# A fused layer on eight cores: attention's filler matmuls handed out in quarters of an output instead of halves

## The chip, the cores and the metric

One Trainium2 chip, all eight cores, one launch. The metric is the device time in microseconds of the slowest core. TensorE (PE) does the matmuls, VectorE (DVE) and ScalarE (ACT) read its results out of eight PSUM banks, GpSimd (POOL) and SyncE (SP) issue the DMAs.

## The reference

Four sequences of 2048 tokens, width 2048, 16 heads of 128. Cut to what matters:

```python
x = X + attn(layernorm(X))          # causal, scale 128**-0.25 on Q and on K
x = x + ffn(layernorm(x))           # silu(x@Wg.T) * (x@Wu.T) @ Wd.T, integer weights minus 128, row scales

def attn(X):
    Q = (X @ Wq.T + bq) * scale; K = (X @ Wk.T + bk) * scale; V = X @ Wv.T + bv
    P = softmax(where(causal, Q @ K.T, -inf))
    return (P @ V) @ Wo.T + bo
```

## The kernel before, in words

**Two roles.** Two cores share one sequence. The even core owns the first nine tiles of 128 tokens (`ROLES[0]`), the odd core the last seven, which look back at all sixteen (`ROLES[1]`). Each computes K and V for all tokens that its own queries see. In the odd role one head of K is 4 outputs of 512 columns, one head of Q 2 outputs of 448, and V comes in blocks of four heads, 16 outputs a block. Each such output is 16 matmuls that accumulate in one PSUM bank.

**Slots.** Attention on the odd core runs over 16 heads of 7 slots, one query tile a slot, the widest first (2048 keys, then 1920, down to 1280). In slot k, PE runs in this order: `pe_s` (scores of slot k into banks 0 to 3), filler of place 0, transposes of the first 8 blocks of the probabilities of slot k-1 (part 0, `pe_tr`), filler of place 1, transposes of the other 2 to 8 blocks (part 1), and in the first two slots of a head the product with V of the head before (`pe_av`). DVE takes the row maxima of slot k (`dve_max`, L616), copies part 0 out of bank 4 (`dve_copy_p`, L644), scales the probabilities of slot k once the exponentials are there (`dve_scale`, L628), and copies part 1. ACT does the exponentials of slot k (L892), and only then empties the banks of the filler outputs that end in slot k (`act_proj`, L879, L882, L885).

**Waits.** The scores of slot k+1 wait for the exponentials of slot k. Part 1's transposes wait for the copy of part 0, as both use bank 4. Filler outputs alternate between banks 6 and 7, so the first matmul of an output waits until the output two before it has been emptied.

**Filler.** `fill_b` makes the list. In head h it is K and Q of head h+1 and a share of V (`vshare`: 4 outputs in heads 0 and 5 to 12, 3 in heads 1 to 4, none in 13 and 14), in head 15 the first of four column blocks of the output projection for heads 0 to 13 (`("o", 0, tt)`, 14 matmuls an output, L1049). Each output is cut into two halves of 8 (7) matmuls, and the list of halves is spread over the places: 14 in a head, 13 in heads 13 and 14, 17 in head 15:

```python
units = [(f, half) for f in fs for half in range(2)]
for pos in range(npos):
    k = h * self.ns + pos // 2
    out[k][pos % 2] += units[pos * len(units) // npos:(pos + 1) * len(units) // npos]
```

**Beside it.** Once the last Q output is done (slot 104, place 0), SP loads the residual into `xa` in four pieces. When the last has landed, POOL adds the bias to the second piece (`add_bo`, L497) on SBUF, which takes 6.99 us. After attention PE does the rest of the output projection (L1132) and the whole FFN.

Of the kernel before, what the change touches and what calls it, by code (L numbers as in the profile page):

```python
# [25 lines left out]
OH = 14  # L26
# [3 lines left out]
class Role:  # L30
# [93 lines left out]
    def fill_b(self):  # L124

        out = [[[], []] for _ in range(self.nslot + 2)]
        vs = [("v", b, i) for b in range(1, 4) for i in range(self.nt)]
        for h in range(H):
            if h < H - 1:
                fs = [("k", h + 1, p) for p in range(self.kp)] + [("q", h + 1, p) for p in range(self.qp)]  # L130
                n = self.vshare[h]
                fs, vs = fs + vs[:n], vs[n:]

                npos = 2 * self.ns if n else 2 * self.ns - 1
            else:
                fs = [("o", 0, tt) for tt in range(self.no)]
                npos = 2 * self.ns + 3
            units = [(f, half) for f in fs for half in range(2)]
            for pos in range(npos):
                k = h * self.ns + pos // 2  # L140
                out[k][pos % 2] += units[pos * len(units) // npos:(pos + 1) * len(units) // npos]
        return out
# [4 lines left out]

    def ends(self, k, pos):

        return [f for f, half in self.fb[k][pos] if half]  # L150


ROLES = [
# [58 lines left out]
def build_nc():  # L212
# [22 lines left out]
    with ExitStack() as ctx:  # L235
# [65 lines left out]
        def bank(i):  # L301
            return psf[:, i * 512:(i + 1) * 512]
# [677 lines left out]
        def pe_transpose_tile(t, m, i):  # L980
            t.wait_ge(ln_nm, i + 1)
            for half in range(2):
                if i:
                    t.wait_ge(ln_ev, 2 * (i - 1) + half + 1)
                for c in range(8):
                    mm = t.transpose(bank16(4 + half)[:, c * 128:(c + 1) * 128],  # L986
                                     m.pb[i % 2][:, (half * 8 + c) * 128:(half * 8 + c + 1) * 128], IDT.ap())
                mm.then_inc(ln_tr, 1)

        def pe_proj_half(t, r, m, f, half):  # L990
            kind, h, part = f
            n = r.pj[f]
            if half == 0:
                if n >= 2:
                    t.wait_ge(pj_ev, n - 1)
                if kind == "k":
                    if part == 0:
                        t.wait_ge(wkl, 16 * (h + 1))
                    if h == 0:
                        t.wait_ge(ln_ev, 2 * (part + 1) * r.kw // 128)  # L1000
                elif kind == "q":
                    if part == 0:
                        t.wait_ge(wql, 16 * (h + 1))
                    if h == 0:
                        t.wait_ge(ln_ev, 2 * (r.first + -(-(part + 1) * r.qw // 128)))
                else:
                    if h == 0:
                        t.wait_ge(ln_ev, 2 * (part + 1))
            pe_proj_chunks(t, r, m, f, 8 * half, 8 * half + 8)

        def pe_proj_chunks(t, r, m, f, ca, cb):
            kind, h, part = f
            n = r.pj[f]
            for c in range(ca, cb):
                if kind == "k":
                    out = bank(6 + n % 2)[:, 0:r.kw]
                    lhs = m.wk[:, c * 128:(c + 1) * 128]
                    c0 = c * r.all + part * r.kw
                    rhs = m.h1[:, c0:c0 + r.kw]
                elif kind == "q":  # L1020
                    out = bank(6 + n % 2)[:, 0:r.qw]
                    lhs = m.wq[:, c * 128:(c + 1) * 128]
                    c0 = c * r.all + r.first * 128 + part * r.qw
                    rhs = m.h1[:, c0:c0 + r.qw]
                else:
                    if part == 0 and c % 4 == 0:
                        t.wait_ge(wvl[c // 4], 16 * (h + 1))
                    out = bank(6 + n % 2)
                    c0 = c * r.all + part * 128
                    lhs = m.h1[:, c0:c0 + 128]  # L1030
                    rhs = m.wv[:, c * 512:(c + 1) * 512]
                mm = t.matmul(out, lhs, rhs, start=(c == 0), stop=(c == NCH - 1))  # L1032
            if cb == NCH:
                mm.then_inc(pj_mm, 1)

        def pe_o_part_half(t, r, m, tt, half):
            n = r.npj + tt
            if half == 0:
                if tt == 0:
                    t.wait_ge(wol[0], 16)  # L1040
                    t.wait_ge(av_ev, max(i for (h, _), i in r.avn.items() if h < OH) + 1)

                if tt < 2:
                    t.wait_ge(pj_ev, n - 1)
                else:
                    t.wait_ge(o_ev, tt - 1)
            for c in range(OH // 2 * half, OH // 2 * (half + 1)):
                c0 = c * r.own + tt * 128
                mm = t.matmul(bank(6 + n % 2), m.at[:, c0:c0 + 128], m.wo[0][:, c * 512:(c + 1) * 512],  # L1049
                              start=(c == 0), stop=(c == OH - 1))  # L1050
            if half:
                mm.then_inc(o_mm, 1)

        def pe_fill(t, r, m, units):
            for f, half in units:
                if f[0] == "o":
                    pe_o_part_half(t, r, m, f[2], half)
                else:
                    pe_proj_half(t, r, m, f, half)

        def pe_s(t, r, m, k):
            h = k // r.ns
# [175 lines left out]
        def pe_share(t, r, m):  # L1238
            t.wait_ge(c_id, 16)
            pe_transpose_tile(t, m, 0)  # L1240
            pe_transpose_tile(t, m, 1)

            t.wait_ge(ln_ev, 2)
            pe_proj_chunks(t, r, m, ("v", 0, 0), 0, 4)
            t.wait_ge(ln_ev, 4)
            for q in range(4):
                if q:
                    pe_proj_chunks(t, r, m, ("v", 0, 0), 4 * q, 4 * q + 4)
                pe_proj_chunks(t, r, m, ("v", 0, 1), 4 * q, 4 * q + 4)
            for i in range(2, r.nt):  # L1250
                pe_transpose_tile(t, m, i)
                for f in r.fa[i]:
                    pe_proj_half(t, r, m, f, 0)
                    pe_proj_half(t, r, m, f, 1)
            t.wait_ge(c_msk, 16)
            t.wait_ge(ln_ev, 2 * r.nt)
            for k in range(r.nslot + 2):
                if k < r.nslot:
                    pe_s(t, r, m, k)
                for part in range(2):  # L1260
                    pe_fill(t, r, m, r.fb[k][part])
                    if 1 <= k <= r.nslot and part < len(r.t_parts(k - 1)):
                        pe_tr(t, r, m, k - 1, part)
                for h, g in r.avs(k):
                    pe_av(t, r, m, h, g)
            t.wait_ge(av_ev, len(r.avn))
            t.wait_ge(s_ex, r.tb[r.nslot])
            t.wait_ge(p_ev, r.ncopy)
            for n, (dm, tt, _) in enumerate(r.oseq):
                pe_o(t, r, m, n)  # L1270
                if dm == 3 and tt >= 2:
                    pe_transpose_tile(t, m, r.nt + tt - 2)
            pe_plain(t, r, m, 0, 0)
            pe_transpose_tile(t, m, r.nt + r.no - 2)
            pe_plain(t, r, m, 0, 1)
            pe_transpose_tile(t, m, r.nt + r.no - 1)
            for q in range(2, r.nq):
                pe_plain(t, r, m, 0, q)
            for q in range(r.nq):
                pe_plain(t, r, m, 1, q)  # L1280
            for s in range(2, 2 * NSL):
                pe_slab(t, r, m, s)

            early = min(8, r.no)
            for p in range(4):
                for n in range(early):
                    pe_d_part(t, r, m, n, p)
            for n in range(early, 4 * r.no):
                for p in range(4):
                    pe_d_part(t, r, m, n, p)  # L1290
# [31 lines left out]
        def pe_program(t):  # L1322
            with t.If(t.partition_id() % 2 == 0):
                pe_share(t, ROLES[0], first)
            with t.Else():
                pe_share(t, ROLES[1], last)
# [79 lines left out]
```

## Time and profile before

| | |
|---|---|
| median of 3 runs | 1717.8 us (1717.77 to 1841.92) |
| profiled execution | 1718.67 us, span of its slowest core 1716.8 us |
| even cores' spans | 1701.0 to 1704.7 us |
| odd cores' spans | 1714.3 to 1716.8 us |
| PE busy in the span | 1655.0 us (96%) |
| DVE, ACT busy | 1001.5 us (58%), 603.3 us (35%) |
| mean of all scalings L628 | 713 ns |
| attention on core 7 | about 131 to 889 us |

The views show core 7, one of the two slowest, where nothing else is said. In a timeline, times are microseconds from the span's start. A row gives start, duration, engine, line, operation, tiles and count, and in brackets the idle time before it with what ended it. Matmuls overlap in the pipeline, so a row's duration has a tail that the next row covers.

### The profile page before, as it was taken

What the parts mean: (1) busy time and instruction counts of PE and PEld (TensorE: products, weight loads), DVE (VectorE), ACT (ScalarE), POOL (GpSimd) and SP (SyncE); (2) the same over time, 40 slices, a digit from 0 to 9 for tenths busy, and PEclk for the clock granted to TensorE, in tenths of its full rate; (3) what the DMA queues carried; (4) which work ended last, traced back from release to release, by engine and by line L of the source; (5) the groups of instructions that cost most, each with busy time, mean ns of one, the idle gap of its engine ahead of it and who ended that gap; (6) DMA issues with size and microseconds to landing.
All of it is one profiled execution on the core that took longest, in us unless ns stands there. A gap on an engine that the chain in (4) does not pass through costs nothing.

```text
span 1716.8 us, 25938 instructions; the slowest of 8 cores (1701.0 to 1716.8 us)
## 1 busy us (share of the span) xinstructions
PE 1655.0 (96%) x9504; PEld 851.4 (50%) x9504; DVE 1001.5 (58%) x1391; ACT 603.3 (35%) x701; POOL 113.0 (7%) x165
## 2 busy tenths in 40 slices
PE   3999999999999999999879999999999999999998
PEld 1554555555555555555434545555555554444444
DVE  4735555555555555556745668888888886142211
ACT  1544444343333433334310435555555553000000
POOL 0000000000000000000042010000000001000000
PEclk9999999999999999999989999999999999999999
DMA  9624111140112310131564665555555664996720
GB/s 237 196 64 86 25 17 22 25 75 13 26 25 34 66 26 13 25 62 26 138 157 78 206 111 100 100 99 103 99 102 99 99 99 71 199 213 153 177 53 32
DMA packets 39347, 152.37 MB, mean 89 GB/s; under 512 B 4912, under 2 KB 4912, under 8 KB 33712
## 3 DMA queue, kind: packets, MB, share of 16 engines
q0 software_dynamic: 22608, 103.29, 34.6%
q1 hardware_dynamic: 16608, 47.33, 8.3%
q8 instruction: 83, 1.36, 0.3%
q14 instruction: 48, 0.39, 0.1%
HBM read 239.21 MB, written 14.68 MB: 148 GB/s over the span
## 4 chain that ended last, share of the span: by engine, by line
PE 91%; DVE 3%; issue 3%; DMA 1%; ACT 1%; DVEq 0%; POOL 0%; ACTq 0%; SPq 0%; POOLq 0%
PE PS L1032 29%; PE PS L1191 26%; PE PS L1233 15%; PE PS L1108 5%; PE PS L1074 4%; PE PS L1091 4%; PE PS L1132 4%; DVE SM L616 2%; PE PS L1172 1%; DMA AR<-wvp 1%; PE PS L986 1%; ACT AR L892 1%; PE PS L1049 1%; DMA AR<-x 0%; PE PS L1076 0%
## 5 line engine op out<-in xcount | busy, mean ns | idle before, releaser
L1032 PE MATMUL PS<-AR 128*128 128x512 bf16 (+1 forms) x2560 | 580.2, 376 | 7.1 <-ACT AR L871 7.1
L1191 PE MATMUL PS<-AR 128*128 128x448 bf16 x2352 | 445.2, 352 | 1.5 <-DVE AR L837 1.2
L1032 PEld LDWEIGHTS PS<-AR 128*128 128x128 bf16 x2560 | 242.6, 98 | 256.7 <-issue 14.6
L1191 PEld LDWEIGHTS PS<-AR 128*128 128x128 bf16 x2352 | 230.0, 98 | 216.8 <-issue 2.3
L892 ACT ACTIVATE AR<-PS,SM 128x2048 bf16<-128x2048 f32 (+6 forms) x112 | 184.6, 1648 | 310.8 <-DVE SM L616 310.7
L1233 PE MATMUL PS<-AR 128*128 128x512 bf16 x1232 | 266.1, 379 | 0.0
L616 DVE TENSOR_REDUCE SM<-PS 128x1 f32<-128x2048 f32 (+6 forms) x112 | 211.6, 1889 | 90.0 <-PE PS L1076 86.2
L644 DVE COPY AR<-PS 128x1024 bf16<-128x1024 bf16 x224 | 132.1, 590 | 163.2 <-PE PS L1091 162.6
L1233 PEld LDWEIGHTS PS<-AR 128*128 128x128 bf16 x1232 | 120.5, 98 | 145.3
L941 ACT ACTIVATE AR<-AR,SM 128x2048 bf16<-128x2048 bf16 x82 | 159.3, 1993 | 0.0
L1091 PEld LDWEIGHTS PS<-IDT,AR 128*128 128x128 bf16 x1456 | 100.1, 98 | 65.0 <-issue 18.1
L1091 PE MATMUL PS<-IDT,AR 128*128 128x128 bf16 x1456 | 118.7, 220 | 13.6 <-DVE AR L644 13.6
L946 ACT ACTIVATE AR<-PS 128x448 f32<-128x448 f32 x84 | 45.7, 544 | 213.2 <-PE PS L1191 213.2
L779 DVE TENSOR_TENSOR PS<-PS,AR 128x512 f32<-128x512 f32 x28 | 19.6, 698 | 172.6 <-PE PS L1233 172.6
L1074 PE MATMUL PS<-AR 128*128 128x512 bf16 (+3 forms) x400 | 97.4, 361 | 6.7 <-ACT AR L892 5.0
L628 DVE TENSOR_SCALAR AR<-AR,SM 128x2048 bf16<-128x2048 bf16 (+6 forms) x112 | 79.8, 713 | 13.1 <-DVE SM L625 1.4
L1108 PE MATMUL PS<-AR 128*128 128x512 bf16 (+1 forms) x448 | 84.1, 339 | 0.5 <-issue 0.2
L1132 PE MATMUL PS<-AR 128*128 128x512 bf16 x350 | 76.4, 379 | 1.1 <-ACT AR L900 1.1
L885 ACT ACTIVATE AR<-PS 128x512 bf16<-128x512 f32 x64 | 38.1, 595 | 81.4 <-PE PS L1032 81.4
L1108 PEld LDWEIGHTS PS<-AR 128*128 128x128 bf16 x448 | 42.6, 98 | 37.1 <-issue 1.1
L625 DVE RECIPROCAL SM<-SM 128x1 f32<-128x1 f32 x112 | 18.0, 160 | 72.2 <-ACT AR L892 72.2
L1132 PEld LDWEIGHTS PS<-AR 128*128 128x128 bf16 x350 | 34.0, 98 | 41.4 <-issue 1.3
(68 smaller groups left out, 1093.5 us busy)
## 6 DMA issues: line engine op xcount, KB each, us to landing
AR<-wgp POOLq DMA_DIRECT2D x44, 512.0 KB, 6.8
AR<-wup POOLq DMA_DIRECT2D x44, 512.0 KB, 6.7
AR<-x SPq DMA_DIRECT2D x16, 1024.0 KB, 5.6
AR<-wdp POOLq DMA_DIRECT2D x8, 1408.0 KB, 32.5
AR<-wvp POOLq DMA_DIRECT2D x16, 512.0 KB, 9.4
AR<-wkp POOLq DMA_DIRECT2D x16, 512.0 KB, 5.1
AR<-wqp POOLq DMA_DIRECT2D x16, 512.0 KB, 5.2
AR<-wop POOLq DMA_DIRECT2D x4, 2048.0 KB, 14.5
```

What stands on the lines that cost most here:

```text
L616: v.reduce_max(neg_max(k, i), psf[:, c0:c0 + r.width(j)], axis=AX.X, negate=True).then_inc(s_mx, 1)
L628: v.tensor_scalar_mul(p, p, row_rcp(k, i)).then_inc(s_sc, 1)
L644: v.tensor_copy(dst, src).then_inc(p_ev, 1)
L892: a.activation(m.pb[k % 2][:, c0:c0 + w], psf[:, c0:c0 + w], AF.Exp, bias=neg_max(k, i), scale=1.0, accum_out=row_sum(k, i)).then_inc(s_ex, 1)
L941: a.activation(w, w, AF.Identity, bias=sm(41)).then_inc(wr_cv[row], 1)
L1032: mm = t.matmul(out, lhs, rhs, start=(c == 0), stop=(c == NCH - 1))
L1074: t.matmul(psf[:, a0:a1], q, m.kb[h % 2][:, a0 - c0:a1 - c0], start=True, stop=a1 < c1)
L1091: mm = t.transpose(bank16(4)[:, col * 128:(col + 1) * 128], m.pb[k % 2][:, c0 + kt * 128:c0 + (kt + 1) * 128], IDT.ap())
L1108: mm = t.matmul(bank(5)[:, q0:gw], m.vt[h // 4 % 2][:, v0:v0 + 128], m.pt[g][:, kt * gw + q0:(kt + 1) * gw], start=(kt == 0), stop=(kt == ...
L1132: mm = t.matmul(bank(o_bank(n)), m.at[:, c0:c0 + 128], m.wo[dm][:, c * 512:(c + 1) * 512], start=(c == c1), stop=(c == NCH - 1))
L1191: mm = t.matmul(ring(j)[:, 0:r.hw], w[:, c * 128:(c + 1) * 128], h[:, c, :], start=(c == 0), stop=(c == 7))
L1233: mm = t.matmul(ring(j), m.a[k][:, tt * 128:(tt + 1) * 128], m.wd[dm % 2][p][:, (k - k0) * 512:(k - k0 + 1) * 512], start=(k == 0), stop=( ...
```

## The change

`fill_b` cuts each output into four quarters instead of two halves and spreads the quarters over the same places in the same order. A quarter is 4 matmuls of a K, Q or V output, and 3 or 4 of an output-projection one. The waits stay with an output's first matmul and the signal with its last. In the list that results every output still ends in the same slot and place as before, so what DVE and ACT do stays in its order. The prologue's outputs, also issued in quarters now, run back to back as before.

```diff
-            units = [(f, half) for f in fs for half in range(2)]
+            units = [(f, quarter) for f in fs for quarter in range(4)]
...
-        return [f for f, half in self.fb[k][pos] if half]
+        return [f for f, quarter in self.fb[k][pos] if quarter == 3]
...
-        def pe_proj_half(t, r, m, f, half):
+        def pe_proj_quarter(t, r, m, f, quarter):
...
-            if half == 0:
+            if quarter == 0:
...
-            pe_proj_chunks(t, r, m, f, 8 * half, 8 * half + 8)
+            pe_proj_chunks(t, r, m, f, 4 * quarter, 4 * quarter + 4)
...
-        def pe_o_part_half(t, r, m, tt, half):
+        def pe_o_part_quarter(t, r, m, tt, quarter):
...
-            for c in range(OH // 2 * half, OH // 2 * (half + 1)):
+            for c in range(OH * quarter // 4, OH * (quarter + 1) // 4):
...
-            if half:
+            if quarter == 3:
                 mm.then_inc(o_mm, 1)
```

The odd core's filler matmuls in each slot (place 0 + place 1), counted from the two lists:

```
head (slots)        halves                                   quarters
0, 5 to 12 (7)      8+8* 16+8 16+8 16+8 8+16 8+16 8+16       8+12 12+12 12+12 12+8 12+12 12+12 12+12
1 to 4 (7)          8+8 8+16 8+8 16+8 8+8 16+8 8+16          8+12 8+12 8+12 12+8 12+8 12+8 12+12
13, 14 (7)          0+8 8+8 8+8 8+8 8+8 8+8 8+0              4+8 8+8 8+8 4+8 8+8 8+8 8+0
15 (9)              0+7 7+7 7+0 7+7 7+7 7+0 7+7 7+7 7+0      3+7 4+7 7+3 7+7 4+7 7+3 7+7 4+7 7+0
* the third slot of such a head: halves k.2 | k.3 k.3, quarters k.2 k.3 k.3 | k.3 k.3 q.0
```

## Rows read from the trace of the kernel before

**Rows 1.** Spans and granted TensorE clock of the cores.

```profile
core 2: 1704.7 us, clock 0.997
...
core 7: 1716.8 us, clock 0.996
```

**Rows 2.** Stretches of core 7: length, then each engine's busy time, PEclk, DMA.

```profile
360.00:758.00 398.00, 396.81 (x2521) 211.98 (x2520) 217.83 (x283) 155.35 (x210) 13.21 (x25) 1.00 0.20 34
758.00:890.00 132.00, 116.66 (x761) 62.65 (x761) 84.07 (x112) 47.09 (x62) 10.99 (x9) 0.97 0.40 100
```

**Rows 3.** What PE waited for, whole span: us in total, times, longest.

```profile
PE PS L1091 <- DVE AR L644: 10.7, 8, 3.2
...
PE PS L1074 <- ACT AR L892: 5.0, 5, 2.5
```

**Rows 4.** PE timeline, first and second slot of head 0.

```profile
131.42 3.62 PE L1032 MATMUL PS<-AR 128*128 128x512 bf16 x16
137.56 1.76 PE L1074 MATMUL PS<-AR 128*128 128x512 bf16 x4 [2.52 <-ACT AR L892]
```

**Rows 5.** PE timeline, third slot of a head with four V outputs.

```profile
623.03 0.92 PE L1074 MATMUL PS<-AR 128*128 128x512 bf16 x4
...
623.84 3.62 PE L1032 MATMUL PS<-AR 128*128 128x512 bf16 x16
...
627.74 1.89 PE L1032 MATMUL PS<-AR 128*128 128x512 bf16 x8
```

**Rows 6.** ACT timeline, same slot: the first filler bank is emptied.

```profile
627.98 0.68 ACT L879 ACTIVATE AR<-PS,BKS 128x512 bf16<-128x512 f32 x1
```

**Rows 7.** PE timeline of core 0, filler of place 1 in two slots.

```profile
522.37 2.76 PE L1032 MATMUL PS<-AR 128*128 128x384 bf16 x16
...
531.93 3.06 PE L1032 MATMUL PS<-AR 128*128 128x384 bf16 x16
```

**Rows 8.** ACT timeline of core 0, same slot.

```profile
532.80 0.59 ACT L879 ACTIVATE AR<-PS,BKS 128x384 bf16<-128x384 f32 x1
```

**Rows 9.** PE timeline, head 4 (three V outputs), ends of its third and fifth slot.

```profile
245.49 0.55 PE L1091 MATMUL PS<-IDT,AR 128*128 128x128 bf16 x7
245.97 0.86 PE L1074 MATMUL PS<-AR 128*128 128x512 bf16 x4
...
256.44 0.44 PE L1091 MATMUL PS<-IDT,AR 128*128 128x128 bf16 x5
256.86 0.75 PE L1074 MATMUL PS<-AR 128*128 128x512 bf16 x3
```

**Rows 10.** PE timeline, head 13, first and fourth slot.

```profile
757.43 0.27 PE L1091 MATMUL PS<-IDT,AR 128*128 128x128 bf16 x2 [0.97 <-DVE AR L644]
...
777.90 0.50 PE L1091 MATMUL PS<-IDT,AR 128*128 128x128 bf16 x6
778.47 0.81 PE L1074 MATMUL PS<-AR 128*128 128x512 bf16 x3
```

**Rows 11.** PE timeline, head 15: part 1 of its second slot, and after the last scores.

```profile
844.07 0.61 PE L1091 MATMUL PS<-IDT,AR 128*128 128x128 bf16 x8
...
878.09 1.01 PE L1091 MATMUL PS<-IDT,AR 128*128 128x128 bf16 x8 [3.17 <-DVE AR L644]
```

**Rows 12.** DVE timeline, head 15.

```profile
842.95 0.68 DVE L644 COPY AR<-PS 128x1024 bf16<-128x1024 bf16 x1
...
873.38 4.30 DVE L628 TENSOR_SCALAR AR<-AR,SM 128x1280 bf16<-128x1280 bf16 x1
```

**Rows 13.** POOL timeline, head 15.

```profile
870.33 6.99 POOL L497 TENSOR_TENSOR AR<-AR 128x3584 f32<-128x3584 f32 x1
```

**Rows 14.** Two short stretches of core 7, columns as in Rows 2.

```profile
138.00:140.00 2.00, 2.00 (x7) 0.80 (x6) 1.01 (x2) 0.00 (x0) 0.00 (x0) 0.50 1.01 154
...
868.00:870.00 2.00, 2.00 (x8) 0.87 (x6) 1.92 (x3) 0.00 (x0) 0.74 (x2) 0.50 0.03 10
```

**Rows 15.** What PE waited for on core 0, 131 to 600 us.

```profile
PE PS L1032 <- ACT AR L879: 12.9, 9, 1.4
```

More of the change, by code:

```diff
@@ L1034, in pe_proj_chunks @@
                 mm.then_inc(pj_mm, 1)
-        def pe_o_part_half(t, r, m, tt, half):
+        def pe_o_part_quarter(t, r, m, tt, quarter):
             n = r.npj + tt
-            if half == 0:
+            if quarter == 0:
                 if tt == 0:
@@ L1050, in pe_o_part_half @@
                               start=(c == 0), stop=(c == OH - 1))
-            if half:
+            if quarter == 3:
                 mm.then_inc(o_mm, 1)
         def pe_fill(t, r, m, units):
-            for f, half in units:
+            for f, quarter in units:
                 if f[0] == "o":
-                    pe_o_part_half(t, r, m, f[2], half)
+                    pe_o_part_quarter(t, r, m, f[2], quarter)
                 else:
-                    pe_proj_half(t, r, m, f, half)
+                    pe_proj_quarter(t, r, m, f, quarter)
         def pe_s(t, r, m, k):
@@ L1252, in pe_share @@
                 for f in r.fa[i]:
-                    pe_proj_half(t, r, m, f, 0)
-                    pe_proj_half(t, r, m, f, 1)
+                    for quarter in range(4):
+                        pe_proj_quarter(t, r, m, f, quarter)
             t.wait_ge(c_msk, 16)
```

## The prediction

> **What bounds the kernel now.** I read the spans of the cores first: the odd cores set the time, and the slowest even core of the other role ends 12.1 us earlier [rows 1]. So what the quarters do to the even cores counts only beyond 12 us, and I follow core 7. The table of stretches comes next: in heads 5 to 12 PE is busy 396.81 of 398 us, in heads 13 to 15 it is busy 116.66 of 132 us at a mean clock of 0.97 [rows 2]. Filler can't be handed out better where PE is never idle; what there is to win lies in the last three heads, about 15 us, and in the first slots. The list of PE's waits names two kinds inside attention: part 1's transposes on DVE's copy of part 0, and the scores on the exponentials [rows 3]. Then the PE timeline, slot by slot, beside the counts of filler matmuls ahead of the rows.
>
> **The rule that I use for a slot.** A slot is as long as the longer of two things: PE's own work, or the chain scores, row maximum, exponentials, next scores. A matmul moved out of a slot shortens it only if PE's work was the longer one; a matmul moved in costs nothing only if PE stood idle at that point. So moving filler saves time only if it leaves a PE-bound slot and enters an idle one. The numbers of matmuls, waits and signals stay the same. A 512-wide matmul costs 0.216 us: a run of 16 took 3.62 us and one of 8 took 1.89 us, and the difference over 8 is 0.216 [rows 5].
>
> **Head 0.** Its first slot has no transposes, so 16 matmuls end near 134.9 us, and PE then stands 2.52 us by the record until the scores of slot 1 at 137.56 [rows 4]. The quarters put 4 more there: 4 x 0.216 = 0.86 us inside the idle time. They come out of the third and fourth slot of the head, where PE is the bound. **-0.86 us.** Cover: the exponentials there also wait for a table, so they can't come earlier; nothing is next late, as PE is then 1.7 us early instead of 2.5.
>
> **Heads 1 to 4** (three V outputs). Halves give slots of 16 and 24 matmuls in turn. Two of the 16-slots end on the chain: the third slot's 7 transposes start at 245.49 and would let the scores start 7 x 0.056 = 0.39 us on, at 245.88, but they start at 245.97; the fifth slot's 5 would give 256.72, and it is 256.86 [rows 9]. (0.056 is the step of a transpose: 0.61 us for 8, 0.55 us for 7 [rows 9, 11].) That is 0.23 us a head. With 20 matmuls in each, PE is the bound in both. The other changes, +4 in the first slot and -4 in the second, fourth and sixth, leave slots in which PE is the bound before and after, so they cancel and only the gaps go. **4 x -0.23 = -0.92 us.**
>
> **Heads 0 and 5 to 12** (four V outputs). Halves already give 24 in nearly each slot. The quarters move 4 from the fourth slot to the first, both PE-bound: nothing. But they make one new wait. With halves the first Q output began in the fourth slot. With quarters its first 4 matmuls stand at the end of the third, behind all the rest of place 1. That output uses the bank of the third K output, which ends at place 0 of the same slot and which ACT empties only after the exponentials of this very slot. The copy there runs from 627.98 for 0.68 us [rows 6], to 628.66, 5.63 us after the scores began at 623.03. PE would be at this matmul at 623.84 + 12 x 0.216 + 0.45 (8 transposes) + 8 x 0.216 = 628.61, 5.58 us after the scores. The time from the end of a copy to PE is read on an even core: 16 narrow matmuls whose ninth needs the bank emptied at 532.80 + 0.59 = 533.39 took 3.06 us, where such a run without a wait took 2.76. A matmul of 384 columns is 0.216 x 384/512 = 0.162, so PE's ninth was due at 531.93 + 8 x 0.162 = 533.23 and went 0.30 later, at 533.53, 0.14 after the copy [rows 7, 8]. So the new wait is 628.66 + 0.14 - 628.61 = 0.19, say 0.2 us. Behind it on PE stand 3 more matmuls, part 1's transposes and the next scores, so it lands on the path in full. Nine heads: **9 x +0.2 = +1.8 us.** Bounds: 0 if the copy comes 0.2 us earlier, and from above the longest wait of this kind in the trace, 1.4 us [rows 15], which times nine is 12.6 us.
>
> **Heads 13 and 14** (no V). Here the halves leave place 0 of the first slot empty and PE waits 0.97 us for DVE [rows 10]. The quarters put 4 matmuls there (0.86 us). DVE's copy is no earlier, as it queues behind the row maximum, so part 1 starts where it did. These 4 come from the fourth slot. There the 6 transposes would free the scores at 777.90 + 0.34 = 778.24, and they start at 778.47 [rows 10]: the chain is the bound by 0.23 us, and taking 0.86 us of PE's work out only makes that idle time 1.1 us. Work moves from one slot that is not PE-bound to another: **0.** What is late next is what was late before. This is the main reason that I expect little: the 13 us of idle time come from heads that have too little filler in all, not from its grain.
>
> **Head 15** (output projection). Its first, third and sixth slot each have an empty place and get 3 matmuls there; the second, fifth and eighth slot give 3 each. Only the second slot was PE-bound. It gives 0.65 us of work, but its part 1, at 844.07 now [rows 11], can't start before DVE's copy, 842.95 + 0.68 = 843.63 [rows 12] + 0.14 = 843.77: -0.3 us. It is not kept. The last big wait, 3.17 us [rows 11], is DVE's scaling of the last slot, which took 4.30 us from 873.38 to 877.68 [rows 12], against a mean of 0.71. POOL's bias addition ran from 870.33 to 877.32 [rows 13]: the scaling ends with it. That addition waits for DMAs issued when the last Q output ended, in slot 104, so being 0.3 us early makes only a longer wait. **0.** The PE matmuls after it are the same 14 and the same products with V.
>
> The Trainium skill (GPSIMD Engine Reference, the table of specifications) says that GpSimd's SBUF interfaces are shared with VectorE and that instructions of DVE in a 2-port mode contend. The rows agree: the scaling, SBUF to SBUF, was held, and by this the 0.3 us is lost; without such a rule the sum would be 0.3 us lower.
>
> **Loads.** K's and Q's weights are issued when the last output of the head before ends, which stays in its place; its end moves by less than 1 us and they are needed a head later: nothing.
>
> **The sum.** -0.86 - 0.92 + 1.8 + 0 + 0 = 0.0 us on a span of 1716.8 us. The profiled execution took 1718.67 us, 0.9 above the median of 1717.8, so I put the change on the median: **1717.8 us**.
>
> **The rivals.**
>
> *The wait for the bank is larger (slower).* One mechanism in one place: the first Q quarter behind ACT's copy of the third K output. It decides from 5.58 us after the scores: each 0.1 us that the copy comes later costs 0.9 us over nine heads. At the 1.4 us of rows 15 the sum is -1.8 + 12.6 = +10.8, **1728.6 us**. For it: ACT is strict in its order, and the margin is negative already. Against: the exponentials don't move, as DVE's maximum starts with the scores in either version. Chance 0.12, most of it for a time below 1722.
>
> *The clock stays up (faster).* Both stretches at 0.50, the 1.2 GHz level, follow idle time: one the 2.52 us in head 0, the other the string of waits before 868 [rows 4, 14]. In the first, the scores took 1.76 us for 4 matmuls where rows 5 have 0.92, about -0.8, and as much again in the filler behind it; after POOL's addition 8 transposes took 1.01 us against 0.61 [rows 11], and with the filler that follows some 1.6 us. If shorter idle times spare both, it is -3.2 us: **1714.6 us**. Against: 1.7 us of idle time remain where 2.52 were, and the second stretch keeps its idle sum. Chance 0.16. The Trainium skill (TensorE: Matmul & The Clock Gate, "A second HAM failure mode: psum-queue depth-cycling") holds that frequent micro-idles between matmul groups make the clock fall and recover; that rule speaks for this rival, and no row here shows which of the two it would be.
>
> *The scaling escapes POOL.* If DVE comes to it 3.05 us earlier, before 870.33, the 3.17 us go: **1714.6 us**. My own steps give 0.3 of the 3.05. Chance 0.05.
>
> *The idle time of the last heads goes after all.* If quarters filled all waits of rows 3 but the 3.17, some 12 us: about **1706 us**, just above the even cores. Against: heads 13 and 14 above. Chance 0.04.
>
> *The even cores become the bound.* The quarters start some of their outputs earlier too, in the slot in which the bank's last user ends; at 1.4 us a wait [rows 15] it takes nine new ones to use up the 12.1 us, and a few more give **1721 us**. Chance 0.03.
>
> **How the numbers follow.** The forecast, 1716 to 1720 us by its bounds (no new wait: -1.8; a wait twice as long: +1.8), has 0.60. The range reaches to the clock and the escape rivals below and to a bank wait of 0.5 us above (-1.8 + 4.5 = +2.7), each with about 1 us for the spread between runs: 1713.8 to 1721.5, some 0.85. A measurement of this kernel can tell about 2%, 34 us, from no change: no case reaches that. Faster 0.01, same 0.98, slower 0.01.
>
> **What would show it.** In the profile after: PE waits on the copy L879 in nine slots, 0.2 us each, at the start of a run of 4 Q matmuls; the wait before the first scores of slot 1 near 1.7 us; heads 1 to 4 each 0.2 us shorter; heads 13 and 14 as long as before, with an idle time near 1.1 us before the fifth scores; the end of attention tied to POOL's addition. Wrong if the wait on L879 is over 0.5 us, if head 13 becomes shorter, or if an even core ends last.

## The result, and the profile after

The changed kernel takes 1710.36 us (median of 7 runs) against 1717.8 us before: ratio 0.9952, 95% interval 0.9940 to 0.9963, so 7.4 us or 0.5% less, a small difference but clear of noise. The forecast was 1717.8 us, the range 1713.8 to 1721.5; the time lies below it. In some runs one die or both show a lower clock and the time is longer; the medians are over all runs, while the ratios, the single runs named and the counts of cores leave those runs or dies out.

The spans of the cores say where the difference is. [Rows 1] has an odd core 12 us behind the even ones; after, all end together, at 1703.5 to 1706.8 us, and an even core is the last:

```profile
core 1: 1703.5 us, clock 0.998
core 2: 1706.8 us, clock 0.997
...
core 5: 1705.7 us, clock 0.997
...
core 7: 1704.3 us, clock 0.998
```

I took from the PE timelines of every odd core the first scores, the last scores (slot 111) and the first matmul of the output projection after attention. (Ranges over the four odd cores; the rows of DVE and POOL count from the last scores.)

```
us                                    before          after
first scores at                       127.0 to 130.5  124.9 to 127.3
first scores to last scores           736.8 to 737.0  735.9 to 736.0
last scores to output projection      22.2 to 25.5    15.2
rest                                  827.3 to 827.4  827.3 to 827.5
DVE's last scaling starts (takes)     +5.9 to +6.0    +4.4 (0.55)
                                      (4.3 to 7.2)
POOL's addition starts                +3.0 to +5.9    +6.0 to +8.8
```

So 7 to 10 us come out of the stretch after the last scores, 1 out of attention, and 2 on average out of the start, where the two kernels issue the same instructions. What is in the 7 us is seen on PE. The first view is the timeline of core 7 after, from a wait in head 15 to the output projection; it answers to [rows 11].

```profile
830.88 0.27 PE L1091 MATMUL PS<-IDT,AR 128*128 128x128 bf16 x2 [0.54 <-DVE AR L644]
...
862.26 1.67 PE L1049 MATMUL PS<-AR 128*128 128x512 bf16 x7
...
867.07 0.61 PE L1091 MATMUL PS<-IDT,AR 128*128 128x128 bf16 x8
867.51 1.67 PE L1049 MATMUL PS<-AR 128*128 128x512 bf16 x7
...
876.88 3.40 PE L1132 MATMUL PS<-AR 128*128 128x512 bf16 x15 [1.14 <-ACT AR L900]
```

The same two places in the kernel before (core 7), beside the last of [rows 11]:

```profile
868.11 3.18 PE L1049 MATMUL PS<-AR 128*128 128x512 bf16 x7
...
889.50 2.75 PE L1132 MATMUL PS<-AR 128*128 128x512 bf16 x12 [1.15 <-ACT AR L900]
```

Seven matmuls took 3.18 us at a granted clock of 0.50 [rows 14] and take 1.67 now; the wait of 3.17 us is gone, and so is the second fall of the clock behind it, which the before kernel shows on each odd core (it begins 10.6 to 11.2 us after the last scores). DVE and POOL after, which answer to [rows 12, 13]:

```profile
866.11 0.55 DVE L628 TENSOR_SCALAR AR<-AR,SM 128x1280 bf16<-128x1280 bf16 x1
```

```profile
867.62 7.01 POOL L497 TENSOR_TENSOR AR<-AR 128x3584 f32<-128x3584 f32 x1
```

The scaling begins 1.5 us ahead of the addition, where it began 3.05 us behind it. It is the rival that I had called "the scaling escapes POOL".

In attention the slot lengths (from one scores to the next, core 7, before / after) can be held against the forecast's steps, head by head:

```
head 0      7.06/7.06 8.46/6.93 6.83/7.12 6.08/5.33 6.40/6.39 6.50/6.50 6.39/6.39
head 4      8.07/8.92 8.73/7.87 5.19/5.96 6.29/5.44 4.60/5.31 6.50/5.64 6.39/6.39
head 6      8.07/8.92 8.73/8.73 6.83/7.03 6.09/5.33 6.39/6.39 6.50/6.50 6.39/6.39
head 13     7.84/7.85 7.01/7.00 5.19/5.19 5.22/5.23 4.88/4.89 4.54/4.54 4.73/4.74
head 15     7.77/7.69 6.57/6.27 5.20/5.20 5.22/5.22 5.48/5.48 5.14/5.15
```

The place with the new bank wait, third slot of a head with four V outputs, PE and ACT after, answering to [rows 5, 6]:

```profile
618.48 2.75 PE L1032 MATMUL PS<-AR 128*128 128x512 bf16 x12
...
621.52 2.95 PE L1032 MATMUL PS<-AR 128*128 128x512 bf16 x12
```

```profile
622.62 0.68 ACT L879 ACTIVATE AR<-PS,BKS 128x512 bf16<-128x512 f32 x1
```

Place 1 holds 8 matmuls of 512 columns and 4 of 448 and should take 2.64 us, 0.11 less than the 2.75 of place 0; it takes 2.95. So PE waits 0.31 us there for the copy that ends at 623.30, too short a wait to have a row of its own. (The note on this slot beside the change has k.2 | k.3 k.3 for the halves; by its own counts, 16 + 8, and by [rows 5] it is k.2 k.3 | k.3.) Head 0's first wait, answering to [rows 4], and the fourth slot of head 13, answering to the last of [rows 10]:

```profile
126.58 4.48 PE L1032 MATMUL PS<-AR 128*128 128x512 bf16 x20
132.72 0.97 PE L1074 MATMUL PS<-AR 128*128 128x512 bf16 x4 [1.66 <-ACT AR L892]
...
773.16 0.81 PE L1074 MATMUL PS<-AR 128*128 128x512 bf16 x3 [0.74 <-ACT AR L892]
```

The first four scores of slot 1 take 0.97 us where they took 1.76: the clock doesn't fall in head 0 either.

### The profile page after: what moved, and what is told of

It reads as the page before. It is cut to its first block, busy times and chain, and to the rows that moved or that the text cites. A ratio compares the mean times of both kernels' runs of the same rounds, so it can differ in the third digit from the quotient of the medians.

```text
span 1706.8 us, 26535 instructions; the slowest of 8 cores (1703.5 to 1706.8 us)
## 1 busy us (share of the span) xinstructions
PE 1625.1 (95%) x9759; PEld 912.6 (53%) x9856; DVE 809.5 (47%) x1474; ACT 523.0 (31%) x782; POOL 118.9 (7%) x165
## 4 chain that ended last, share of the span: by engine, by line
PE 89%; DVE 3%; ACT 3%; issue 3%; DMA 1%; POOL 0%; DVEq 0%; ACTq 0%; SPq 0%; POOLq 0%
PE PS L1191 22%; PE PS L1233 20%; PE PS L1032 18%; PE PS L1184 13%; PE PS L1132 5%; PE PS L1108 2%; DVE SM L616 2%; PE PS L1074 2%; PE PS L1091 2%; PE PS L1172 2%; PE PS L1049 2%; ACT AR L892 1%; DMA AR<-wvp 1%; PE PS L986 1%; ACT AR L900 1%
## 5 line engine op out<-in xcount | busy, mean ns | idle before, releaser
L1032 PE MATMUL PS<-AR 128*128 128x384 bf16 (+1 forms) x2093 | 394.2, 343 | 29.4 <-ACT AR L879 18.2
L1191 PE MATMUL PS<-AR 128*128 128x384 bf16 x2352 | 389.1, 326 | 0.0
L1233 PE MATMUL PS<-AR 128*128 128x512 bf16 x1552 | 340.2, 379 | 1.7
L1191 PEld LDWEIGHTS PS<-AR 128*128 128x128 bf16 x2352 | 230.1, 98 | 152.1
L1032 PEld LDWEIGHTS PS<-AR 128*128 128x128 bf16 x2112 | 202.3, 98 | 190.3 <-issue 42.0
L1233 PEld LDWEIGHTS PS<-AR 128*128 128x128 bf16 x1584 | 155.0, 98 | 186.8
L1184 PE MATMUL PS<-AR 128*128 128x384 bf16 x1344 | 225.3, 326 | 0.0
L1184 PEld LDWEIGHTS PS<-AR 128*128 128x128 bf16 x1344 | 131.5, 98 | 86.9
L644 DVE COPY AR<-PS 128x128 bf16<-128x128 bf16 (+6 forms) x176 | 68.4, 426 | 185.4 <-PE PS L1091 185.2
L892 ACT ACTIVATE AR<-PS,SM 128x1152 bf16<-128x1152 f32 (+2 forms) x144 | 112.5, 790 | 141.8 <-DVE SM L616 141.8
L616 DVE TENSOR_REDUCE SM<-PS 128x1 f32<-128x1152 f32 (+2 forms) x144 | 109.7, 818 | 84.5 <-PE PS L1076 84.5
L1132 PE MATMUL PS<-AR 128*128 128x512 bf16 x440 | 99.1, 384 | 1.7 <-ACT AR L900 1.1
L1132 PEld LDWEIGHTS PS<-AR 128*128 128x128 bf16 x450 | 44.1, 99 | 54.0 <-issue 3.6
L628 DVE TENSOR_SCALAR AR<-AR,SM 128x1152 bf16<-128x1152 bf16 (+2 forms) x144 | 55.7, 387 | 15.8 <-DVE SM L625 0.5
L1091 PE MATMUL PS<-IDT,AR 128*128 128x128 bf16 x720 | 55.9, 219 | 2.0 <-DVE AR L644 2.0
L1091 PEld LDWEIGHTS PS<-IDT,AR 128*128 128x128 bf16 x720 | 48.1, 98 | 18.0 <-issue 2.3
```

The lines of the kernel that those rows point to most:

```text
L616: v.reduce_max(neg_max(k, i), psf[:, c0:c0 + r.width(j)], axis=AX.X, negate=True).then_inc(s_mx, 1)
L628: v.tensor_scalar_mul(p, p, row_rcp(k, i)).then_inc(s_sc, 1)
L644: v.tensor_copy(dst, src).then_inc(p_ev, 1)
L892: a.activation(m.pb[k % 2][:, c0:c0 + w], psf[:, c0:c0 + w], AF.Exp, bias=neg_max(k, i), scale=1.0, accum_out=row_sum(k, i)).then_inc(s_ex, 1)
L1091: mm = t.transpose(bank16(4)[:, col * 128:(col + 1) * 128], m.pb[k % 2][:, c0 + kt * 128:c0 + (kt + 1) * 128], IDT.ap())
L1132: mm = t.matmul(bank(o_bank(n)), m.at[:, c0:c0 + 128], m.wo[dm][:, c * 512:(c + 1) * 512], start=(c == c1), stop=(c == NCH - 1))
```

## The experiments

The theory from this profile: 4 matmuls more in head 0's first slot, and the finer spread in head 15, keep the clock up; the last scaling comes 1.6 us earlier for it, and is done before POOL's addition. The rival: what changed is when the transfers land that the addition waits for, by the odd cores' earlier start or the even cores' 3.3 us longer attention (core 0: 499.0 us from the first to the last scores before, 502.3 after). In these kernels the number of parts became a function of role and head. The edits name its value; each kernel was timed beside the kernel before on the same chip.

```diff
-            units = [(f, half) for f in fs for half in range(2)]
+            n = self.grain(h)
+            units = [(f, (i, n)) for f in fs for i in range(n)]
```

**Quarters on the odd cores only.** `return 4 if self.first else 2`

> Quarters on the odd cores only, halves on the even ones. If each role answers for its own part, the odd cores' attention takes 736 us from the first scores to the last and 15.2 us more to the output projection, their spans are 1703 to 1706 us, and the even cores keep theirs of before: 479.0 us of attention instead of 481.6, spans 1701 to 1704. Time then 1707 to 1708 us. Rival: the odd cores' gain comes from the even cores being later, so that their transfers fall elsewhere; then the odd cores' tail stays at 22 us or over and the time at 1714 to 1718 us.

1716.66 us, ratio 0.9976 (0.9955 to 0.9996), but with two levels: four of its runs lie at 1706.6 to 1708.3 and five at 1716.6 to 1717.6. The profiled run (1706.89 us) is of the first kind and has nearly each number expected: odd spans 1702.1 to 1705.0, 735.6 to 735.9 us of attention, 15.20 us after it, even cores 1701.4 to 1703.5. In runs of the other kind one or two odd cores end at 1714 to 1716 and the others at 1705. So whether a core collides is drawn anew in each run, and the kernel's time is that of the worst of four draws. From here on I count odd cores that end late (over 1711.5 us; in the kernel before the two groups lie near 1705 and 1714.7). In the kernel before it is 170 of 230 (75 of 100, 55 of 72 and 40 of 58 on three chips); here it is 8 of 40.

**Quarters in head 15 alone, odd cores.** `return 4 if self.first and h == H - 1 else 2`

> Halves everywhere but in head 15 of the odd cores. If the large gain comes from how head 15's output projection is spread (shorter idle times, so the clock stays up, so the last scaling on DVE is done before POOL's addition begins), the stretch from the last scores to the output projection falls from 22.2 us to 15.2 by this part alone, while attention before it stays at 737 us: time about 1710 us. Rival: the gain needs the other heads too or was a matter of when the odd cores started; then the tail stays at 22 us and the time at 1717.

1718.17 us, 0.9988 (0.9968 to 1.0007): late are 16 of 32, against 75 of 100 before on this chip. In the profiled run the clock falls in head 0 as before and not in head 15; the scaling is at +4.43 on all four cores. On three the addition begins at +4.75 to +5.25 and the stretch is 15.24 to 15.31 us; on core 5 it begins first, at +3.13, and the stretch is 22.64. Core 5, DVE (here L633 is the scaling), then POOL (L502 the addition):

```profile
869.35 6.05 DVE L633 TENSOR_SCALAR AR<-AR,SM 128x1280 bf16<-128x1280 bf16 x1
```

```profile
868.06 6.99 POOL L502 TENSOR_TENSOR AR<-AR 128x3584 f32<-128x3584 f32 x1
```

The part does what was expected to the clock, not to the time: it makes the escape likelier, one core in two instead of one in four, and that is not enough for the worst of four.

**Quarters everywhere but in head 15 of the odd cores.** `return 2 if self.first and h == H - 1 else 4`

> Quarters everywhere but in head 15 of the odd cores. By the theory that head 15's spread makes the large gain: the tail is 22 us or more again, the granted clock falls to 0.5 before the last slot, attention keeps the 1 us that the quarters gain in heads 0 to 14, the even cores stay at 1705 us, time about 1716. Rival: tail near 15 us and 1709 us.

1709.87 us, 0.9962 (0.9944 to 0.998); late 3 of 40; the stretch is 15.6 us on all four profiled cores. My theory of head 15's spread fell here: its halves lose 0.4 us, no more. The clock fell neither in head 0 nor in head 15.

**Halves, and POOL waits for the scaling.**

```diff
             g.wait_ge(c_bob, 16)
+            g.wait_ge(s_sc, r.tb[r.nslot])
             add_bo(g, r, m, 1)
```

> Halves as before; POOL's first bias addition waits for DVE's last scaling of attention. If the collision of the two is the whole of it, the tail falls from 22.2 us to 15.2 and the time to about 1710. If the collision is a part and the fall of the clock the other, the scaling takes 0.55 us, the clock still falls to 0.5 before the last slot, and the tail is 17 to 18.5 us: time about 1713. If the addition, now later, holds up the output projection, the gain is lost: 1717 or more.

1712.18 us, 0.9963 (0.9949 to 0.9977), late 0 of 24; with this wait no core can collide. The second case: three cores have the fall of the clock, scaling at +5.8 to +6.0, and 17.2 us; core 5 has it in neither head, scaling at +4.43, and 15.55 us. Core 3, PE (L1055 is the output projection's filler, L1138 its rest), where the fall and not the collision is left:

```profile
866.08 3.10 PE L1055 MATMUL PS<-AR 128*128 128x512 bf16 x7
...
872.90 0.61 PE L1097 MATMUL PS<-IDT,AR 128*128 128x128 bf16 x8
...
882.71 1.46 PE L1138 MATMUL PS<-AR 128*128 128x512 bf16 x6 [1.15 <-ACT AR L906]
```

So of the 22.2 us of core 7, 5.0 are the collision (22.2 - 17.2, the held scaling and the second fall of the clock behind it) and 1.6 the first fall (17.2 - 15.6). On core 3, whose stretch was 25.5 us, the collision is 8.3.

**Quarters in head 0 alone, odd cores.** `return 4 if self.first and h == 0 else 2`

> Quarters in head 0 of the odd cores alone, halves in all else. Theory: the 4 matmuls more in head 0's first slot keep the clock from falling there, and where it doesn't fall there it doesn't fall in head 15 either, though head 15 is untouched; so the scaling starts 4.43 us after the last scores instead of 6.03 and most odd cores escape POOL's addition: tail 15.6 us, attention about 734.9 us, most odd cores near 1705 and some near 1714. Rival, that head 15's own idle times decide the fall there: clock lost before the scaling 1.7 us as before, scaling at 6.03, tail 22 us on all odd cores, time 1716.

1716.78 us, 0.999 (0.9979 to 1.0002), late 18 of 34. Attention 734.7 to 734.8 us, as expected: head 0 alone is worth 2.2 us. No core lost clock in head 0; in head 15 three did not and core 1 did. So the theory that head 0 decides head 15 failed on one core of four, and half of the cores are late where few were expected. Core 3 and core 1, granted clock after the last scores at 861.1 (columns as in [rows 2]):

```profile
862.00:864.00 2.00, 2.00 (x17) 1.15 (x16) 1.66 (x2) 0.25 (x1) 0.00 (x0) 1.00 1.04 383
```

```profile
862.00:864.00 2.00, 2.00 (x6) 0.71 (x5) 1.60 (x2) 0.31 (x1) 0.00 (x0) 0.50 1.05 388
```

**Halves, with the exponential's table loaded early.**

```diff
             a.wait_ge(c_bv, 16)
+            a.activation(sm(42), sm(40), AF.Exp)
             for k in range(r.nslot + 2):
```

> Halves, and one small exponential on ACT ahead of head 0, so that the table load of 1.28 us is out of the wait for the first exponentials. Theory: the idle time in slot 0 falls from 2.5 to 1.2 us, the clock stays up in head 0 and for that reason in head 15: attention 737.0 - 1.3 - 1.7 = 734.0 us, scaling 4.43 us after the last scores, most odd cores near 1704 and some near 1712. Rival: the clock in head 15 falls as before, tail 22 us, time 1714.

1714.96 us, 0.9978 (0.9967 to 0.999). Slot 0 is 5.77 us instead of 7.06, no clock is lost in head 0, attention is 734.0 to 734.1 us, as expected. In head 15 the clock falls on two cores of four. 16 of 36 end over 1711.5 us, but attention is 3 us shorter here and that bound no longer parts the groups: the addition comes first on three of the four profiled cores, and two of these end at 1708.9 and 1710.4 us; 24 of 36 end over 1708.5. On core 1 the addition beats the scaling by 0.2 us even without a fall. Over all the profiles of this document, with halves in head 15: where the clock fell in head 0 it fell in head 15 ahead of the scaling on 10 cores of 11, where it had not, on 3 of 13; with quarters in head 15 it fell on none of 24, though it had fallen in head 0 on 7 of them. With halves, the first fall goes with the second; that it causes it isn't shown.

**The changed kernel, and POOL waits for the scaling.** `return 4`, and the wait above.

> The changed kernel, with POOL's addition waiting for DVE's last scaling. Theory: tail 15.2 us on every odd core in every run, no odd core above 1710; the even cores at 1705 as in the changed kernel set the time with them, 1708 to 1710 us. If the changed kernel never collided, nothing differs from it.

1709.49 us, 0.995 (0.9933 to 0.9967); late 0 of 22; 15.2 us on each core. It is the changed kernel's time: there 1 odd core of 24 was late, so little is left to take.

**Quarters on the even cores only.** `return 2 if self.first else 4`

> Quarters on the even cores only; the odd cores' instructions are those of before. If only the odd cores' own order matters, their attention stays at 737.0 us, scaling at 6.03 us after the last scores and three quarters of them end at 1712 us or later, time 1718. If the even cores being 2.7 us later shifts the transfers that POOL's addition waits for, the addition starts later after the last scores than the 3.0 to 5.9 us of before (6 to 9 as in the changed kernel) and under half of the odd cores end late. Even cores: attention 2.7 us longer than before, spans about 1705.

1719.17 us, 1.0004 (0.9986 to 1.0021). The odd cores run the instructions of before, attention 737.0 us, yet only 17 of 38 are late, where 40 of 58 are before on the same chip. The time is no better, because in 8 of 9 runs some core is still late, and the late ones end later: three at 1717.9 to 1718.2 us in the profiled run, as a scaling that begins just behind the addition is held for nearly all of it (6.5 to 7.1 us). The expectation on the addition held on no core: it begins at +5.2 to +5.8, within the 3.0 to 5.9 of before. On three cores it still comes before the scaling at +6.03; on core 7 the clock fell in head 0 and not in head 15, and its stretch is 15.55 us.

**Quarters on the odd cores, not in head 0.** `return 4 if self.first and h > 0 else 2`

> Quarters on the odd cores in heads 1 to 15, halves in head 0 and on the even cores. Head 0 loses its 1.7 us to the clock as before, attention is 736.4 + 2.1 us less what heads 1 to 4 gain, 738 us; in head 15 the quarters keep the clock up also after a fall in head 0, so the scaling starts at 4.43 us. Then the early cores end at 1706 to 1708 and late ones, with the addition at 3 to 5 us, number as many as in the kernel with quarters in head 15 alone (16 of 32). Rival: with the fall in head 0 the clock falls in head 15 too, all late.

1719.36 us, 1.0005 (0.9991 to 1.0018); late 21 of 38; scaling at +4.43, and attention 737.9 to 738.1 us on the three cores where the clock fell in head 0, as expected (736.4 on core 5, where it did not). In the profiled run the addition begins at +3.9 to +4.2, just ahead, on all four cores, and the stretch is 23.8 to 24.3 us.

**A version from what these show.** Quarters on the odd cores in heads 0 to 4 and 15, the wait on POOL, the early table.

```diff
+        return 4 if self.first and (h < 5 or h == H - 1) else 2
```

> Quarters only where they help by the slot lengths (odd cores, heads 0 to 4 and 15), halves elsewhere and on the even cores, POOL waits for the last scaling, early table load. Theory: attention on the odd cores 735.9 - 8 x 0.3 - 1.3 = 732.2 us, tail 15.2, odd spans 1699 to 1703; even cores 1701 to 1704 less up to 1.3, so these set the time: about 1705 us. Rival: the bank wait isn't what the eight heads lose, then 2.4 us more.

1705.42 us, 0.9927 (0.9898 to 0.9956), from four runs at 1705.0 to 1705.9. Attention on the odd cores is 732.1 to 732.2 us, the stretch after it 15.24, late none of 16. It takes 0.7% less than before, and its four runs all lie under the fastest of the changed kernel (1708.66) and of the changed kernel with the wait on the same chip (1707.8 to 1709.8); their ratios' intervals still overlap, so that the 4 us between them rest on these few runs. In its PE timeline the first wait of head 0 is 0.38 us (L1081 the scores):

```profile
134.24 0.97 PE L1081 MATMUL PS<-AR 128*128 128x512 bf16 x4 [0.38 <-ACT AR L898]
```

**What stays open.** In every one of the 48 profiled odd cores the long stretch goes with an addition that began before the scaling, and the short one with the reverse. What sets the addition's time isn't settled. It follows the last transfer of the residual and came between +1.8 and +8.8 us. Three loads stand in a row before it: SP issues the first piece of the residual as soon as the last Q output is done, POOL issues a block of the output projection's weights (`wol[1]`) when that has landed, and SP the other three pieces when the block has. Core 7 before and after, the three pieces (last scores at 867.34 and 861.67):

```profile
851.40 3.51 SPq L431 DMA_DIRECT2D AR<-x  x3
```

```profile
848.37 3.50 SPq L431 DMA_DIRECT2D AR<-x  x3
```

Over the 48 cores the first piece goes out 37.4 to 37.8 us before the last scores, so it moves by 0.4 us only; from there to the block's issue it takes 7.7 to 11.0 us, to the three pieces 12.6 to 15.6, and to the point where POOL goes on 17.4 to 20.0. Where POOL doesn't wait for the scaling, the spread of the addition is the spread of these loads, not of PE's work. Quarters on the even cores go with fewer late cores both times (40 of 58 to 17 of 38 on one chip; with the odd cores' quarters 8 of 40 to 1 of 24, where chance alone could do as much). That the even cores' transfers do it is argued, not shown. Nor do I know why attention starts anywhere between 123.6 and 130.5 us.

## Why the prediction was wrong, point by point

- **What bounds the kernel**: right before (odd cores), and incomplete. That what the quarters do to the even cores "counts only beyond 12 us" held only while the odd cores stood still. The even cores' attention became 3.3 us longer, and core 2 ends last at 1706.8 us: the sign "if an even core ends last" came true, though at a time far below the 1721 us of that rival. On core 0 the 3.3 us are in heads 4 (0.66), 13 (1.31) and 14 (1.36). In each the first slot got 4 matmuls of 384 columns (0.65 us) and the slot that gave them stayed as long. In heads 13 and 14 the middle slot became 0.65 us longer too, with as many matmuls as before: a run that was held by 0.30 us before [rows 7] now waits 0.78 us by the record behind its eighth matmul:

```profile
535.81 2.11 PE L1032 MATMUL PS<-AR 128*128 128x384 bf16 x12 [0.78 <-ACT AR L879]
```

- **Head 0**, -0.86 and +0.2: the idle time went from 2.52 to 1.66 as said, but the head became 2.0 us shorter on core 7, 8.46 to 6.93 in slot 1. The fall of the clock, which I had kept for a rival, is the larger part; the kernel with quarters in head 0 alone shows 2.2.
- **Heads 1 to 4**, -0.23 each: 45.76 to 45.54 us, -0.22. Right.
- **Heads 5 to 12**, +0.2 each: 48.99 to 49.29, +0.30. The wait is where it was forecast, but 0.31 us long and not 0.19. The slot grew by only 0.20 (6.83 to 7.03) as 4 of its matmuls now have 448 columns, 0.11 us less; the first slot got 4 of 512 columns and the fourth gave 4 of 448 (0.86 and 0.76), so the widths cancel over the head and the wait is left. PE went on 0.25 us after the copy's end (623.30 to 623.55), not the 0.14 read on an even core. Over nine heads the term is some 2.8 us, not 1.8.
- **Heads 13, 14**: 0 forecast; 39.41 to 39.44 and 39.34 to 39.33. Right, with the fourth slot's work replaced by idle time (0.74 us by the record, 1.1 forecast).
- **Head 15**: this is the step that failed. The -0.3 us in the second slot is right (6.57 to 6.27), and so is the wait between scaling and POOL. Wrong is "It is not kept" and the 0 for the end: the stretch after the last scores went from 22.2 to 15.2 us on core 7. I took the addition's start as tied to slot 104, though three loads in a row stand between, and PE's distance to it as given, from one execution. Both moved. The scaling came 1.6 us earlier, as the clock stayed up where I had written "the second stretch keeps its idle sum". It doesn't: from head 15's first scores to its last PE idled 6.24 us before and 5.06 after. The addition came 2.7 to 5.8 us later after the last scores, core by core. Together they turned a lead of POOL by 3.05 us into one of DVE by 1.5, worth 7 us, not the 3.17 of the one row: the held scaling also brings the fall of the clock behind it.
- **The rivals**: the escape (chance 0.05, 3.2 us) and the clock (0.16, 3.2 us) both came true, the first only in part by the second: with the scaling still at +6.03 it would have been ahead of the addition on three of the four cores (+7.3, +8.6, +8.8) and behind it on core 7 (+5.95). The later addition did that, and its cause stays open. I had priced them as if apart, and asked whether my steps gave 3.05 us on one core instead of how often a core collides at all. The kernel before escapes on 60 of 230 odd cores by itself; two of the four odd cores shown stand within 0.2 and 2.4 us of the edge.

The Trainium skill (TensorE: Matmul & The Clock Gate, "A second HAM failure mode: psum-queue depth-cycling") says that frequent micro-idles between groups of matmuls make the clock fall and recover. The rows of head 15 agree in part. The falls come behind a string of such waits: with 1.18, 1.01 and 1.35 us among them the clock fell on 13 of 24 cores. But with those three broken by filler into 0.54, 0.19, 0.36, 0.67 and 0.71 us there are more waits, shorter ones, and it fell on none of 24.

The Trainium skill (GPSIMD Engine Reference, the table of specifications) says that GpSimd shares SBUF interfaces with VectorE. The rows agree: the scaling, SBUF to SBUF, took 0.55 to 0.66 us where it began 0.3 us or more ahead of the addition, and 3.1 to 7.2 us where it began behind, ending some 0.35 us after the addition did; the copies out of PSUM took 0.69 us in either case.

## What to carry to other kernels

Filler saves time only where it leaves a slot bound by the engine and enters an idle one, and head lengths worked out so were right to 0.1 us where the clock did not change. A race between two engines' instructions that nothing orders is not a term of a sum but a chance, and a kernel on several cores takes the worst of the draws: look at where every core stands, and order the two (here one wait on POOL, worth 6 us) before tuning what surrounds them. Small changes of idle time can decide whether the clock falls (2.52 us against 1.66 in head 0), and what that costs may come due on another engine.

## What the runs showed of the hardware that was not expected

A scaling on DVE from SBUF to SBUF that starts after a 7.0 us addition on POOL is held to its end (up to 7.2 us for a 0.55 us instruction); one that starts 0.3 to 0.8 us ahead of it is not. After 2.5 us of idle time in head 0 the clock fell on 18 of 20 profiled cores, which cost 1.5 to 1.7 us in the next slot; after 1.66 us it did not fall on any of the 20 profiled cores that have quarters in head 0 and the late table.
